# A three-layer graph attention kernel: exponentials, mask and leaky maximum, input features and the transposes of h at other chunks of the step

## Chip, cores and metric

One core of one Trainium2 chip runs the whole program. The metric is the device time of one execution in microseconds, as the median of several runs. TensorE is PE in the profile, VectorE is DVE, ScalarE is ACT, GpSimd is POOL, and SyncE, which issues most DMAs, is SP.

## The reference

The input x is 64 graphs of 128 nodes with 256 features; adj is a 0/1 matrix of 128 x 128 for each graph. The feed-forward part has 1024 hidden units.

```python
def layernorm(x, gamma, beta):
    mu = jnp.mean(x, axis=-1, keepdims=True)
    var = jnp.var(x, axis=-1, keepdims=True)
    return (x - mu) * jax.lax.rsqrt(var + EPS) * gamma + beta
...
h = jnp.maximum(_layernorm(x, axis=-1), 0.0)
mask = adjacency_matrix.astype(jnp.float32) + jnp.eye(n, dtype=jnp.float32) > 0
x = node_features                      # this h
for l in range(3):
    si = x @ attn_w[l, :d]
    sj = x @ attn_w[l, d:]
    scores = si[:, :, None] + sj[:, None, :] + attn_b[l]
    scores = jnp.where(scores >= 0, scores, 0.2 * scores)
    scores = jnp.where(mask, scores, -jnp.inf)
    attn = jax.nn.softmax(scores, axis=-1)
    agg = jnp.einsum('bij,bjd->bid', attn, x)
    h = layernorm(x + agg, g1[l], beta1[l])
    ff = jax.nn.gelu(h @ W1[l] + b1[l], approximate=False) @ W2[l] + b2[l]
    x = layernorm(h + ff, g2[l], beta2[l])
# output: the original x + the x of the last layer
```

## The kernel before

**Steps and chunks.** Four graphs (512 tokens) make an item; 16 items and 3 layers make 48 steps. A step has 8 chunks of 128 hidden units, `c` = 0 to 7. The first and last steps of a layer are written out; the others run in a loop of two steps a turn, where the values that semaphores are compared with are computed in registers. Layer 0 also has to read and normalise the input, which it does for the item four ahead while there is one.

**The order of work** is written by hand: each engine has one instruction list, a function `body(l, i, p)` that says what goes into which chunk, and it runs that list strictly in order. Engines meet only through semaphores. There is no planner. In a step, `n` is the item in its feed-forward part, `prev` the one before it (second layer norm), `nxt` the next one (softmax division, residual, first layer norm, transposes), `far` the one two ahead (attention matrix) and `last` the one three ahead (its scores). `new` is the input item four ahead.

**TensorE** in chunk c: six matmuls `w1` (L901) into U, a PSUM buffer of two banks, then `w2` (L926, twelve matmuls) of chunk c - 2 into F. Both multiply high and low halves in float32r. `transpose_h` (L885) turns the normalised rows of `nxt`, `transpose_e` (L869) the exponentials of `far`, and `aggregate` (L876) multiplies these with the features.

**ScalarE** in chunk c: `gelu` (L491 into G, L493 into Ghi), both from U. G has two buffers, so `gelu` of chunk c waits until the subtraction of chunk c - 2 has read G. Between these stand `exps` (L420, which needs another activation table than Gelu, so a table is loaded before and after it), `normalise1` (L456), `affine_h` (L466), `features` (L411, input), `copy_eT` (L450) and `add_si` (L433). ScalarE also issues the two small DMAs `store_sj` and `load_sj` that turn a column of scores into a row for all partitions.

**The subtraction** Glo = G - Ghi, `split_g`, is VectorE's (L654) for chunks 1 to 6 and GpSimd's (L362) for chunks 0 and 7. GpSimd's list is: `split_g` of chunk 0, `rstd1` (four small operations, L332 to L337, for `nxt`), `rstd` for `prev` and for the input (L324, L326), `split_h` (L357, two subtractions of 128x512 for `nxt`), in layer 2 `output` (L379, adds the original input to the finished rows of `prev`, 128x1024), and `split_g` of chunk 7.

**VectorE** has the rest: `reciprocal` (L626), `residual` (L636), `statistics1` and `aggregate1`, `dots` (L575), `residual2` (L676), `statistics2` (L682), `aggregate2` (L687), `centre2` (L693), `finish2` (L701), `h_rows` (L665, L667), `copy_s` (L607), the input's `statistics0`, `aggregate0`, `minus_mean` and `mask`, and `mask_leaky_max`: L614 masks, L618 is the leaky maximum, L621 the negative row maximum that `exps` needs.

```python
act.wait_ge(max_steps, 3 * (n + 1))      # exps waits for L621
...
pool.wait_ge(mv1_done, GPI * (n + 1))    # rstd1 waits for aggregate1
...
act.wait_ge(rs1_steps, 4 * n + 4)        # normalise1 waits for rstd1
...
pool.wait_ge(x_done, GPI * (n + 1))      # output waits for finish2
```

## Time and profile before

| | |
|---|---|
| median of 3 runs | 1387.15 us (1383.18 to 1387.34) |
| the profiled execution: time, span | 1387.07 us, 1385.3 us |
| PE busy | 1257.4 us, 91% |
| DVE busy | 1240.7 us, 90% |
| ACT busy | 1060.9 us, 77% |
| POOL busy | 533.8 us, 39% |
| mean granted TensorE clock | 0.989 |

The time of the profiled execution is 1.8 us above its span: what lies before the first and after the last instruction. Two engines are busy nine tenths of the time, and neither is busy all of it, so shares alone do not say which wait ends last. A busy time also includes time in which an instruction has been started but is held up; that is seen only by comparing its duration with other instances of the same operation. Steps are told apart by the first `transpose_h` matmul in each, which comes once a step.

### The profile page before, as it was taken

The numbers are of one execution on the slowest core, as the hardware profiler recorded it, in microseconds if no ns is written. First come the engines' busy times: TensorE is split into PE (matmuls) and PEld (weight loads), VectorE is DVE, ScalarE is ACT, GpSimd is POOL, SyncE is SP. The second block draws the span as 40 slices with busy tenths as digits, with TensorE's granted clock in tenths as the row PEclk, the third lists the DMA queues.
The fourth block names the chain that finished last, engine by engine and source line by source line (L and its number), as shares of the span: only waits on it lengthen the run. The fifth ranks groups of instructions, "written<-read, shape, count | busy, mean of one in ns | idle before, by whom it ended". The sixth has DMA issues, their size and how long they took to land.

```text
span 1385.3 us, 26720 instructions
## 1 busy us (share of the span) xinstructions
PE 1257.4 (91%) x7880; PEld 1115.3 (81%) x7880; DVE 1240.7 (90%) x2963; ACT 1060.9 (77%) x1950; POOL 533.8 (39%) x541
## 2 busy tenths in 40 slices
PE   1499998999999999999999999999999999999997
PEld 1388887888888888888888888888888887888896
DVE  5789989999899899988988998999999999999985
ACT  3678788788787888778777878788787878777863
POOL 3334333343343333333333333333443544454452
PEclk9999999999999999999999999999999999999999
DMA  6111110111210003000000000000111121112112
GB/s 183 53 32 40 54 32 30 30 38 43 67 43 8 17 9 111 17 8 8 8 15 8 8 8 15 9 9 17 39 39 38 45 68 38 42 43 67 38 32 77
DMA packets 58475, 51.32 MB, mean 37 GB/s; under 512 B 13616, under 2 KB 51376, under 8 KB 58416
## 3 DMA queue, kind: packets, MB, share of 16 engines
q1 hardware_dynamic: 44880, 38.17, 9.1%
q10 hardware_dynamic: 13536, 12.42, 3.1%
q8 instruction: 30, 0.49, 0.1%
q14 instruction: 29, 0.24, 0.1%
HBM read 42.09 MB, written 8.48 MB: 37 GB/s over the span
## 4 chain that ended last, share of the span: by engine, by line
PE 37%; DVE 30%; ACT 15%; issue 13%; DVEq 2%; DMA 1%; ACTq 1%; POOL 0%
PE F L926 17%; PE U L901 16%; DVE t L618 5%; DVE junk L575 5%; ACT t L433 4%; DVE st L643 4%; DVE st L682 3%; DVE t L614 3%; DVE F L676 3%; PE T L885 3%; DVE r L636 2%; ACT G L491 2%; ACT Ghi L493 2%; DVE Glo L654 2%; ACT eT L450 1%
## 5 line engine op out<-in xcount | busy, mean ns | idle before, releaser
L926 PE MATMUL F<-W2hi,Ghi 128*128 128x256 f32 x1536 | 448.6, 292 | 49.1 <-DVE Glo L654 44.9
L491 ACT ACTIVATE G<-U,b1c 128x512 f32<-128x512 f32 x384 | 265.1, 690 | 252.5 <-PE U L901 214.0
L926 PE MATMUL F<-W2lo,Ghi 128*128 128x256 f32 x1536 | 430.7, 280 | 0.0
L926 PE MATMUL F<-W2hi,Glo 128*128 128x256 f32 x1536 | 430.4, 280 | 0.0
L926 PEld LDWEIGHTS F<-W2hi,Ghi 128*128 128x128 f32 x1536 | 291.6, 190 | 80.0 <-DVE Glo L654 51.7
L926 PEld LDWEIGHTS F<-W2lo,Ghi 128*128 128x128 f32 x1536 | 291.9, 190 | 11.8
L926 PEld LDWEIGHTS F<-W2hi,Glo 128*128 128x128 f32 x1536 | 291.7, 190 | 0.0
L901 PE MATMUL U<-Hhi,W1hi 128*128 128x512 f32 x768 | 250.5, 408 | 28.9 <-ACT Ghi L493 28.9
L654 DVE TENSOR_TENSOR Glo<-G,Ghi 128x512 fp32r<-128x512 f32 x288 | 244.2, 862 | 26.7 <-ACT Ghi L493 23.7
L493 ACT ACTIVATE Ghi<-U,b1c 128x512 fp32r<-128x512 f32 x384 | 264.6, 689 | 0.0
L362 POOL TENSOR_TENSOR Glo<-G,Ghi 128x512 fp32r<-128x512 f32 x96 | 127.7, 1330 | 305.1 <-ACT Ghi L493 305.1
L901 PE MATMUL U<-Hlo,W1hi 128*128 128x512 f32 x768 | 241.8, 397 | 0.0
L901 PE MATMUL U<-Hhi,W1lo 128*128 128x512 f32 x768 | 241.7, 396 | 0.0
L357 POOL TENSOR_TENSOR Hlo<-hT,Hhi 128x512 fp32r<-128x512 f32 x96 | 177.9, 1869 | 163.5 <-ACT Hhi L466 158.0
L901 PEld LDWEIGHTS U<-Hlo,W1hi 128*128 128x128 f32 x768 | 146.0, 190 | 33.1
L901 PEld LDWEIGHTS U<-Hhi,W1lo 128*128 128x128 f32 x768 | 145.8, 190 | 32.7
L575 DVE SCALAR_TENSOR_TENSOR junk<-xs,rows 128x256 bf16<-128x256 f32 x384 | 143.4, 428 | 18.2 <-DVE st L643 11.8
L901 PEld LDWEIGHTS U<-Hhi,W1hi 128*128 128x128 f32 x768 | 118.1, 191 | 38.1 <-ACT Ghi L493 32.5
L324 POOL TENSOR_TENSOR ve<-mv,epsc 128x4 f32<-128x4 f32 x63 | 18.1, 287 | 242.8 <-DVE mv L687 196.6
L420 ACT ACTIVATE e<-t,negm 128x128 f32<-128x128 f32 x192 | 98.5, 515 | 11.1 <-DVE negm L621 10.5
L456 ACT ACTIVATE r<-r,nmr,rs 128x256 f32<-128x256 f32 x192 | 99.6, 606 | 6.0 <-POOL nmr L337 6.0
L876 PE MATMUL T<-xs,eT 128*128 (+1 forms) x384 | 95.4, 393 | 1.7 <-ACT eT L450 1.5
(67 smaller groups left out, 1845.0 us busy)
## 6 DMA issues: line engine op xcount, KB each, us to landing
xin<-in_x_dram SPq DMA_DIRECT2D x32, 512.0 KB, 3.8
t<-sj_dram ACTq DMA_DIRECT2D x46, 256.0 KB, 3.1
out_dram<-xs SPq DMA_DIRECT2D x15, 512.0 KB, 4.6
adjin<-in_adj_dram SPq DMA_DIRECT2D x16, 256.0 KB, 3.8
W1raw<-in_L_gnn_W_dram SPq DMA_DIRECT2D x3, 1024.0 KB, 7.4
W2raw<-in_L_gnn_W_dram SPq DMA_DIRECT2D x3, 1024.0 KB, 9.7
rows<-in_L_gnn_attn_w_dram SPq DMA_DIRECT2D x3, 256.0 KB, 5.1
rows<-in_L_gnn_g_dram SPq DMA_DIRECT2D x6, 128.0 KB, 4.7
```

Of the source, the lines that this page charges most:

```text
L357: nc.gpsimd.tensor_tensor(Hlo[p][:, k, :], hT[:, k, :], Hhi[p][:, k, :].bitcast(F32), ALU.subtract).then_inc(h_lo, 1)
L362: nc.gpsimd.tensor_tensor(Glo[c % 4][:, :], G[:, c % 2, :], Ghi[c % 4][:, :].bitcast(F32), ALU.subtract).then_inc(glo_pool, 1)
L420: nc.scalar.activation(e[:, q, :], t[:, :, q], ACT.Exp, bias=negm[:, q:q + 1], accum_out=den[:, q:q + 1]).then_inc(exp_done, 1)
L456: nc.scalar.activation(r[:, q, :], r[:, q, :], ACT.Identity, bias=nmr1[:, q:q + 1], scale=rs1[:, q:q + 1]).then_inc(n1_done, 1)
L491: nc.scalar.activation(G[:, c % 2, :], U[:, c % 2, :], ACT.Gelu, bias=b1c[:, l, c:c + 1]).then_inc(gelu_done, 1)
L493: nc.scalar.activation(Ghi[c % 4][:, :], U[:, c % 2, :], ACT.Gelu, bias=b1c[:, l, c:c + 1]).then_inc(gelu_done, 1)
L575: nc.vector.scalar_tensor_tensor(out=junk[:, k % 2, :], in0=xs[:, g, q, :], scalar=1.0, in1=row(l, a), op0=ALU.mult, op1=ALU.mult, accum_o ...
L618: nc.vector.scalar_tensor_tensor(out=t[:, :, :], in0=t[:, :, :], scalar=SLOPE, in1=t[:, :, :], op0=ALU.mult, op1=ALU.max).then_inc(max_ste ...
L654: nc.vector.tensor_tensor(Glo[c % 4][:, :], G[:, c % 2, :], Ghi[c % 4][:, :].bitcast(F32), ALU.subtract).then_inc(glo_ready, 1)
L876: last = nc.tensor.matmul(T[:, q // PER, (q % PER) * D:(q % PER + 1) * D], eT[:, q, :], xs[:, g, q, :], start=True, stop=True, skip_group_ ...
L901: last = nc.tensor.matmul(U[:, c % 2, :], w[:, k, cols], h[:, k, :], start=(at_ == 0), stop=(at_ == len(pairs) - 1))
L926: last = nc.tensor.matmul(F[:, p, b, d0:d0 + D], g[:, toks], w[:, c, :], start=(c == 0 and q % PER == 0 and at_ == 0), stop=(c == KH - 1 a ...
```

## The change

On ScalarE, `exps` moves from behind gelu 0 (for `far`) to behind gelu 7 of the step before (for `last`, the same item); `affine_h` moves from chunk 4 to chunk 3, the input's `features` from chunk 5 to chunk 4, `add_si` from chunk 6 to chunk 5. On TensorE, `transpose_h` moves from chunk 4 to chunk 3. On GpSimd, the two `rstd` change places. On VectorE, `reciprocal` goes to chunk 4 of the step before, `residual2` from chunk 0 to chunk 1, `statistics2` to chunk 2, `aggregate2`, `h_rows` and `copy_s` to chunk 3, `centre2` and `finish2` to chunk 4; `statistics0` goes to chunk 1, `aggregate0` and `minus_mean` to chunk 2, `mask` to chunk 4. `mask_leaky_max` is cut in two: `mask_scores` (L614) stands in chunk 5 and `leaky_max` (L618, L621) in chunk 6, where the whole stood in chunk 7. No operation is added or taken away. In the first step of all, `exps` and `reciprocal` for the item that the prologue has left open keep their old place. The hunks that replace the calls in VectorE's prologue by the two halves, one behind the other, are left out below.

```diff
--- before.py
+++ after.py
@@ -383,10 +383,10 @@
                 split_g(at(l, i, 0), 0)
                 if nxt is not None:
                     rstd1(nxt)
+                if input_group(l, i, 4) is not None:
+                    rstd(input_group(l, i, 4), mv0, in_mv, ve0, rs0, in_rs)
                 if prev is not None:
                     rstd(prev, mv2, mv2_done, ve2, rs2, rs2_steps)
-                if input_group(l, i, 4) is not None:
-                    rstd(input_group(l, i, 4), mv0, in_mv, ve0, rs0, in_rs)
                 if nxt is not None:
                     split_h(nxt, 1 - p)
                 if prev is not None and layer(l, i, -1) == L - 1:
@@ -515,7 +515,7 @@
                 n, nxt, far, last = at(l, i, 0), at(l, i, 1), at(l, i, 2), at(l, i, 3)
                 for c in range(KH):
                     gelu(n, l, c)
-                    if c == 0 and far is not None:
+                    if c == 0 and l == 0 and isinstance(i, int) and i == 0:
                         exps(far)
                     if c == 1:
                         if last_of_layer(l, i):
@@ -524,16 +524,19 @@
                             w2_hi_part(l, 4, 5)
                     if c == 2 and nxt is not None:
                         normalise1(nxt)
-                    if c == 3 and last is not None:
-                        store_sj(last, group(l, i, 3))
-                    if c == 4:
+                    if c == 3:
+                        if last is not None:
+                            store_sj(last, group(l, i, 3))
                         if nxt is not None:
                             affine_h(nxt, layer(l, i, 1), 1 - p)
+                    if c == 4:
                         if last is not None:
                             load_sj(last)
-                    if c == 5:
                         if input_group(l, i, 4) is not None:
                             features(input_group(l, i, 4))
+                    if c == 5:
+                        if last is not None:
+                            add_si(last, 1 - p)
                         if last_of_layer(l, i):
                             w1_hi_part(l + 1, 2, 5)
                         if first_of_layer(l, i):
@@ -541,13 +544,14 @@
                     if c == 6:
                         if far is not None:
                             copy_eT(far)
-                        if last is not None:
-                            add_si(last, 1 - p)
                         if last_of_layer(l, i):
                             w1_hi_part(l + 1, 5, 7)
-                    if c == KH - 1 and last_of_layer(l, i):
-                        w1_hi_part(l + 1, 7, KH)
-                        w2_hi_part(l + 1, 0, 4)
+                    if c == KH - 1:
+                        if last is not None:
+                            exps(last)
+                        if last_of_layer(l, i):
+                            w1_hi_part(l + 1, 7, KH)
+                            w2_hi_part(l + 1, 0, 4)
 
             steps(act, body)
             for q in range(1, GPI, 2):
@@ -606,7 +610,7 @@
                 after(dve, t_ready, GPI * (n - 1))
                 nc.vector.tensor_scalar(ssc[:, p, :], sij[:, g, 0:GPI], ab[:, l:l + 1], None, ALU.add).then_inc(s_copied, 1)
 
-            def mask_leaky_max(n, g, l):
+            def mask_scores(n, g, l):
 
                 if l == 0:
                     dve.wait_ge(mask_done, n + 1)
@@ -614,6 +618,9 @@
                 nc.vector.scalar_tensor_tensor(out=t[:, :, :], in0=masked[:, g, :, :].rearrange("p q j -> p j q"),
                                                scalar=-BIG, in1=t[:, :, :], op0=ALU.mult,
                                                op1=ALU.add).then_inc(max_steps, 1)
+
+            def leaky_max(n):
+
                 dve.wait_ge(max_steps, 3 * n + 1)
                 nc.vector.scalar_tensor_tensor(out=t[:, :, :], in0=t[:, :, :], scalar=SLOPE, in1=t[:, :, :],
                                                op0=ALU.mult, op1=ALU.max).then_inc(max_steps, 1)
@@ -750,21 +759,23 @@
             minus_mean(3)
             dve.wait_ge(cb_ready, 2)
             h_rows(0, 0, 0)
-            mask_leaky_max(2, 2, 0)
+            mask_scores(2, 2, 0)
+            leaky_max(2)
 
             def body(l, i, p):
                 n, nxt, far, last, prev = at(l, i, 0), at(l, i, 1), at(l, i, 2), at(l, i, 3), at(l, i, -1)
                 new = input_group(l, i, 4)
                 for c in range(KH):
-                    if c == 2 and prev is not None:
+                    if c == 3 and prev is not None:
                         dve.wait_ge(bn2, GPI * (prev + 1))
-                    if c == 3 and new is not None:
+                    if c == 2 and new is not None:
                         dve.wait_ge(in_bn, GPI * (new + 1))
                     if c not in POOL_CHUNKS:
                         split_g(n, c)
                     if c == 0:
+                        if l == 0 and isinstance(i, int) and i == 0:
+                            reciprocal(nxt)
                         if nxt is not None:
-                            reciprocal(nxt)
                             residual(nxt, group(l, i, 1))
                             statistics1(nxt)
                             dve.wait_ge(bn1, GPI * (nxt + 1))
@@ -778,44 +789,53 @@
                             dots(last, group(l, i, 3), layer(l, i, 3), range(1, GPI))
                         if first_of_layer(l, i):
                             w2_lo(l, 0, 4)
+                    if c == 1:
+                        if new is not None:
+                            statistics0(new)
                         if prev is not None:
                             residual2(prev, 1 - p)
+                    if c == 2:
+                        if new is not None:
+                            aggregate0(new)
+                        if prev is not None:
                             statistics2(prev, 1 - p)
-                    if c == 2:
-                        if prev is not None:
-                            aggregate2(prev)
-                            centre2(prev, group(l, i, -1), 1 - p, layer(l, i, -1))
-                        if new is not None:
-                            statistics0(new)
                         if last_of_layer(l, i):
                             w1_lo(l + 1, 0, 2)
                         if first_of_layer(l, i):
                             w2_lo(l, 4, 5)
-                    if c == 3:
-                        if new is not None:
-                            aggregate0(new)
-                            mask(new)
-                        if prev is not None:
-                            finish2(prev, group(l, i, -1), layer(l, i, -1))
-                    if c == 4:
                         if new is not None:
                             minus_mean(new)
+                    if c == 3:
+                        if prev is not None:
+                            aggregate2(prev)
                         if l == 1 and isinstance(i, int) and i == ITEMS - 1:
                             dve.wait_ge(cb_ready, L)
                         if nxt is not None:
                             h_rows(nxt, 1 - p, layer(l, i, 1))
                         if last is not None:
                             copy_s(last, group(l, i, 3), 1 - p, layer(l, i, 3))
+                    if c == 4:
+                        if far is not None:
+                            reciprocal(far)
+                        if prev is not None:
+                            centre2(prev, group(l, i, -1), 1 - p, layer(l, i, -1))
+                        if new is not None:
+                            mask(new)
+                        if prev is not None:
+                            finish2(prev, group(l, i, -1), layer(l, i, -1))
                     if c == 5:
                         if last_of_layer(l, i):
                             w1_lo(l + 1, 2, 5)
                         if first_of_layer(l, i):
                             w2_lo(l, 5, KH)
-                    if c == KH - 1:
+                        if last is not None:
+                            mask_scores(last, group(l, i, 3), layer(l, i, 3))
+                    if c == 6:
+                        if last is not None:
+                            leaky_max(last)
                         if l == 1 and isinstance(i, int) and i == ITEMS - 2:
                             add_rows(2)
-                        if last is not None:
-                            mask_leaky_max(last, group(l, i, 3), layer(l, i, 3))
+                    if c == KH - 1:
                         if last_of_layer(l, i):
                             w1_lo(l + 1, 5, 7)
 
@@ -951,7 +971,7 @@
                         w2(n, p, l, c - LAG, first)
                     elif prev is not None:
                         w2(prev, 1 - p, layer(l, i, -1), KH - LAG + c, False)
-                    if c == 4 and nxt is not None:
+                    if c == 3 and nxt is not None:
                         transpose_h(nxt)
 
             steps(pe, body)
```

## Rows read from the trace of the kernel before

**Rows 1.** Stretches cut at the first transpose_h; 11, 6, 11, 5 and 11 steps

```profile
core 0: us, PE busy (x) PEld busy (x) DVE busy (x) ACT busy (x) POOL busy (x), PEclk, DMA share, GB/s
75.22:394.84 319.62, 293.12 (x1806) 258.10 (x1805) 291.61 (x739) 255.66 (x474) 125.78 (x130) 0.97 0.14 43
394.84:555.76 160.92, 154.67 (x987) 137.69 (x985) 150.46 (x366) 133.27 (x246) 59.69 (x62) 1.00 0.11 33
555.76:856.52 300.76, 283.67 (x1807) 252.53 (x1806) 269.77 (x639) 233.72 (x430) 101.86 (x110) 1.00 0.03 10
856.52:989.67 133.15, 128.65 (x823) 114.63 (x822) 124.36 (x299) 110.08 (x203) 47.93 (x50) 1.00 0.04 11
989.67:1291.57 301.90, 284.00 (x1807) 252.83 (x1806) 287.21 (x640) 233.87 (x430) 132.80 (x121) 1.00 0.15 48
```

**Rows 2.** Timeline, PE, layer 1: start us, duration us, idle time before and its releaser

```profile
658.11 0.73 PE L901 MATMUL U<-Hhi,W1hi 128*128 128x512 f32 x2 [0.58 <-ACT Ghi L493]
...
660.86 0.38 PE L926 MATMUL F<-W2hi,Ghi 128*128 128x256 f32 x1 [1.09 <-DVE Glo L654]
```

**Rows 3.** Timeline, ACT, the same step

```profile
652.05 1.28 ACT L420 ACT_TABLE_LOAD   x1
...
656.79 0.69 ACT L491 ACTIVATE G<-U,b1c 128x512 f32<-128x512 f32 x1
657.38 0.68 ACT L493 ACTIVATE Ghi<-U,b1c 128x512 fp32r<-128x512 f32 x1
...
659.09 2.08 ACT L456 ACTIVATE r<-r,nmr,rs 128x256 f32<-128x256 f32 x4
661.05 0.68 ACT L491 ACTIVATE G<-U,b1c 128x512 f32<-128x512 f32 x1
```

**Rows 4.** Timeline, POOL, the same step

```profile
647.62 1.30 POOL L362 TENSOR_TENSOR Glo<-G,Ghi 128x512 fp32r<-128x512 f32 x1 [4.18 <-ACT Ghi L493]
...
655.68 0.20 POOL L332 TENSOR_TENSOR ve<-mv,epsc 128x4 f32<-128x4 f32 x1 [2.28 <-DVE mv L648]
...
657.51 0.20 POOL L337 TENSOR_TENSOR nmr<-nm,rs 128x4 f32<-128x4 f32 x1
```

**Rows 5.** Timeline, DVE, the same step

```profile
646.54 1.07 DVE L614 SCALAR_TENSOR_TENSOR t<-masked,t 128x512 f32<-128x512 f32 x1 [1.54 <-ACT t L433]
647.64 1.82 DVE L618 SCALAR_TENSOR_TENSOR t<-t 128x512 f32<-128x512 f32 x1
649.50 1.06 DVE L621 TENSOR_REDUCE negm<-t 128x4 f32<-128x512 f32 x1
650.48 0.17 DVE L626 RECIPROCAL rden<-den 128x4 f32<-128x4 f32 x1
...
660.13 1.27 DVE L654 TENSOR_TENSOR Glo<-G,Ghi 128x512 fp32r<-128x512 f32 x2
661.33 0.37 DVE L687 BATCH_NORM_AGGREGATE mv<-st 128x2 f32<-128x6 f32 x4
661.65 1.66 DVE L693 SCALAR_TENSOR_TENSOR xs<-F,mv,rows 128x256 f32 x4
...
663.83 1.66 DVE L701 SCALAR_TENSOR_TENSOR xs<-xs,rs,rows 128x256 f32 x4
...
666.01 1.22 DVE L665 TENSOR_TENSOR hres<-r,rows 128x1024 f32<-128x1024 f32 x1
...
668.40 1.26 DVE L607 TENSOR_SCALAR ssc<-sij,ab 128x4 f32 x1
669.73 1.70 DVE L654 TENSOR_TENSOR Glo<-G,Ghi 128x512 fp32r<-128x512 f32 x1
```

**Rows 6.** Timeline, DVE, a written-out step of layer 1

```profile
919.10 0.69 DVE L618 SCALAR_TENSOR_TENSOR t<-t 128x512 f32<-128x512 f32 x1
```

**Rows 7.** Timeline, POOL, layer 2

```profile
1160.03 2.85 POOL L379 TENSOR_TENSOR xs<-xs,xin 128x1024 f32 x1
```

**Rows 8.** Timeline, DVE, the same stretch of layer 2

```profile
1160.94 2.49 DVE L654 TENSOR_TENSOR Glo<-G,Ghi 128x512 fp32r<-128x512 f32 x1 [0.32 <-ACT Ghi L493]
```

**Rows 9.** One line of the kernel, L614: minimum, median and maximum duration in ns

```profile
L614 DVE SCALAR_TENSOR_TENSOR t<-masked,t x48: 1012/1060/1125, 18.9 to 1300.6; 128x512 f32<-128x512 f32 x32, 128x512 f32<-128x512 uint8 x16
```

More of the change, by code:

```diff
@@ L729, in _ @@
             mask(1)
-            mask_leaky_max(0, 0, 0)
+            mask_scores(0, 0, 0)
+            leaky_max(0)
             minus_mean(1)
@@ L741, in _ @@
             minus_mean(2)
-            mask_leaky_max(1, 1, 0)
+            mask_scores(1, 1, 0)
+            leaky_max(1)
             dots(2, 2, 0)
```

## The prediction

> **What bounds the kernel now.** I read the page's shares first, then the step periods, then one step engine by engine. The periods [rows 1] are 29.06 us in layer 0 while there is input to read (319.62 over 11 steps), 27.34 us in layer 1's loop (300.76 over 11), 27.45 us in layer 2's (301.90 over 11) and 26.82 and 26.63 us in the mostly written-out steps between (160.92 over 6, 133.15 over 5). In layer 1 PE stands idle twice a step [rows 2]: 0.58 us for a gelu that the exponentials hold up, and 1.09 us for a `split_g` that stands behind VectorE's long block of chunk 0. Without these two the step would be 27.34 - 0.58 - 1.09 = 25.7 us, which I take as what PE itself needs. DVE is busy 24.5 us of the 27.34 (269.77 over 11) and so is nearly a second bound.
>
> The durations on DVE show one thing more. The leaky maximum took 1.82 us [rows 5], while GpSimd's `split_g` had started 0.02 us ahead of it [rows 4]; in a step where it came first it took 0.69 us [rows 6]. `copy_s`, four columns, took 1.26 us and the `split_g` behind it 1.70, against 0.60 for each of the two at 660.13 [rows 5]. Behind `output`, in layer 2, a `split_g` took 2.49 us [rows 8]. So certain DVE operations stand still while GpSimd works on a large tile, and whoever comes first goes first.
>
> **The change part by part.** No operation is added. Both stalls of PE lose their cause: gelus 1 and 2 are no longer behind the exponentials, and `split_g` of chunk 1 no longer behind `residual2` and `statistics2`. That is worth up to 1.67 us a step. The two table loads around the exponentials stay.
>
> What is late next? `exps` now stands ahead of gelu 0 in ScalarE's list and needs the row maximum that VectorE finishes in chunk 6. That closes a loop. I count it in layer 1 from the end of L621.
>
> First half, off VectorE: 0.1 us until the table load (an estimate; 0 to 0.4), 4.74 from the table load to the gelu behind the exponentials (652.05 to 656.79), 1.27 for that pair of gelus (to 657.38 + 0.68) [rows 3]; then GpSimd's `split_g` of chunk 0, which stands ahead of `rstd1` in its list, 1.30 and 0.1 to start; `rstd1` 2.03 (655.68 to 657.71) [rows 4]; `normalise1`, behind gelu 2, 1.96 and 0.05 to start (659.09 to 661.05); gelu 3, 1.27 and 0.1 until `split_g` of chunk 3 starts [rows 3]. Together 12.9 us. In that time VectorE has the work that lies between 650.48 and 661.33 [rows 5], 10.85 us, so it idles about 2 us and nothing of it can be pulled forward past `split_g` 3.
>
> Second half, all on VectorE and without a gap: `split_g` 0.60, `aggregate2` 0.32 (661.33 to 661.65), `h_rows`, `copy_s` and the next `split_g` 5.42 (666.01 to 671.43, with the standstills that `split_h` causes, as its place among them is the same), `reciprocal` 0.2, `centre2` and `finish2` 1.6 each, `split_g` 0.60, `mask_scores` 1.10, `split_g` 0.60, then leaky maximum and row maximum, 2.92 if GpSimd is ahead (647.64 to 650.56) [rows 5] and 1.78 if not (0.72 + 1.06) [rows 5, 6]. Together 15.0 or 13.8. The other moves (`add_si`, `features`, the mask, `transpose_h`, `affine_h`, both `rstd`) cost nothing here: the t row's DMA is issued while gelu 4 waits, ScalarE and PE reach these places before VectorE does, and if that cover went, each microsecond of `add_si` past `split_g` 5 would lengthen the loop by one.
>
> The loop is thus 27.9 or 26.7 us. Who is first? Gelu 7 waits for `split_g` 5 (G has two buffers): 0.7 us of that operation, 1.27 of gelus and 0.1 later GpSimd asks, 2.1 us after `split_g` 5 began; the leaky maximum would begin 0.60 + 1.10 + 0.60 = 2.3 us after it. GpSimd is ahead by 0.2 us, unless PE makes gelu 7 later. I take three steps in four as blocked: 27.6 us.
>
> Layer 1's loop: (27.6 - 27.34) x 11 = +2.9. Written-out steps have no register work, so I take 27.3 for them: (27.3 - 26.82) x 6 = +2.9.
>
> Layer 2: `output` waits for `finish2`, which now ends in front of `split_g` 5 and `mask_scores`, in the part without a gap; before, it fell where VectorE waited 1.54 us for t anyway [rows 5], which is why layer 2's period was only 0.1 us longer than layer 1's. `output` starts when `split_g` 5 ends. How long it holds: between 1.8 us (2.49 - 0.69) [rows 6, 8] and 2.85 [rows 7]; its row also holds the wait for the operation ahead of it, so I take 2.3. What it holds up first is `mask_scores`. L614 never took more than 1.125 us [rows 9], so no row shows it held up; but no row has it behind a large GpSimd tile either, and operations of its form (L618, two tiles in SBUF) are held up [rows 5]. I take it as held up: 27.9 + 2.3 = 30.2 us, with GpSimd's `split_g` 7 queued behind `output` and so always ahead of the leaky maximum. If it is not held up, `mask_scores` hides 1.0 of it: 29.2. For 11 steps: (30.2 - 27.45) x 11 = +30.3. Of the five steps between the layers four are of the plain kind, (27.3 - 26.63) x 4 = +2.7, and one has an `output`, +3.3.
>
> The Trainium skill, page "SBUF — State Buffer", section "SBUF: two separate sides", gives a rule for such a pair: the port pair that the two engines share is a lock, held for a whole instruction, taken by a VectorE operation with two SBUF inputs against a GpSimd operation that reads SBUF, and the loser stops entirely. By it `mask_scores` is held up (30.2); by L614's row alone it is not (29.2), 11 us less over layer 2. The standstills in the rows agree with the rule.
>
> Layer 0: DVE's input work is 26.51 - 24.52 = 2.0 us a step [rows 1]. The part ahead of `split_g` 3 falls into the 2 us of idling, `mask` does not, and `minus_mean` waits for GpSimd; between 0 and 2.0 I take 1.3: 28.9 us, (28.9 - 29.06) x 11 = -1.8.
>
> Sum: -1.8 + 2.9 + 2.9 + 2.7 + 3.3 + 30.3 = +40. The profiled execution took 1387.07 us, 0.1 us under the median of the runs, so 1427 us.
>
> **Rivals.** First, on the other side, the loop does not close: GpSimd's tiles fall where VectorE does operations that are not held up (PSUM inputs, statistics), the second half is 11.5 us, and PE sets the step at 25.7. For: both stalls are removed, and `centre2` and `statistics2` lie near. Against: `h_rows`, `copy_s` and `split_g` 4 follow `affine_h` as before. It decides once the second half is under 25.7 - 12.9 = 12.8 us. Time: -1.6 x 11 - 1.1 x 6 - 0.9 x 5 - 1.7 x 11, and about -2 x 11 in layer 0: 1387 - 69 = 1318.
>
> Second, the loop is there but the leaky maximum is always first and `mask_scores` runs beside `output`: 26.7 in layer 1 (-7), 28.0 in layer 0 (-12), written-out steps about as before, layer 2 between 28.0 (+6) and 29.2 (+19): 1374 to 1387. For: 0.2 us decides it. Against: VectorE's `split_g` 5 sets the time of both.
>
> Third, the clock. PE now stands still once a step, for 27.6 - 25.7 = 2 us, in layer 2 for over 4, in place of two shorter stops. In layer 0 the granted clock was 0.97 against 1.00 in the other stretches [rows 1], so it does fall to its lower level (1.2 of 2.4 GHz) there. If it fell in every step, the matmuls ahead of gelu 3 would come later by what I estimate as 0.9 us, for some 30 steps: 1427 + 27 = 1454, up to 1480 with the upper bounds.
>
> **How the numbers follow.** Forecast 0.59, first rival 0.17, second 0.16 (0.06 faster, 0.07 the same, 0.03 slower), third 0.08. About 0.3% is what a measurement of this kernel can tell from no change. That gives 0.23 faster, 0.07 same, 0.70 slower. The range is 1374 to 1460: its low end takes in the second rival, its high end the upper bounds of the forecast (0.4 at the start of the loop, every step blocked, 2.85 for `output`, all of layer 0's 2.0) and part of the third; the first is left out.
>
> **What would show it.** Right: ScalarE waits for L621 ahead of the exponentials in most steps; PE's longest wait is for gelu 0, in front of `w1` of chunk 2; a layer 2 step is over 2 us longer than a layer 1 step, with `mask_scores` or the `split_g` behind it lengthened beside `output`. Wrong: no such wait, PE idle under 1 us a step, layer 2 like layer 1; or a first half much shorter than 12.9 us, which would mean that `normalise1` does not wait for GpSimd.

## The result and the profile after

The changed kernel takes 1314.09 us (median of 4 runs, 1313.63 to 1314.33) against 1386.8 us before (median of 4 runs): 0.9481 of it, 95% interval 0.9464 to 0.9497. The prediction, 1427 us with a range down to 1374, had the wrong sign. What came is, in layers 0 and 1, its first rival (the loop does not close and PE sets the step), priced at 1318 us with a chance of 0.17. That this price is so near is in part luck: it had about -22 us in layer 0 and -18.7 in layer 2, where -39.2 and -3.1 were measured.

The windows of the changed kernel, cut as in [rows 1], show where the time went:

```profile
core 0: us, PE busy (x) PEld busy (x) DVE busy (x) ACT busy (x) POOL busy (x), PEclk, DMA share, GB/s
73.31:353.77 280.46, 279.87 (x1806) 251.48 (x1805) 272.49 (x730) 254.05 (x472) 128.89 (x128) 1.00 0.16 49
353.77:507.86 154.09, 152.30 (x987) 137.91 (x986) 143.57 (x365) 134.26 (x247) 67.51 (x62) 1.00 0.11 35
507.86:785.72 277.86, 277.86 (x1807) 252.96 (x1806) 251.07 (x639) 235.73 (x430) 120.13 (x110) 1.00 0.04 11
785.72:914.32 128.60, 126.81 (x822) 114.96 (x821) 119.34 (x298) 110.73 (x203) 55.31 (x50) 1.00 0.04 11
914.32:1213.10 298.78, 282.31 (x1807) 252.58 (x1805) 284.62 (x638) 233.53 (x429) 158.16 (x121) 1.00 0.16 49
```

| stretch | forecast, us | measured, us | step now, us |
|---|---|---|---|
| layer 0, 11 steps | -1.8 | -39.2 | 25.50 |
| 6 steps between | +2.9 | -6.8 | 25.68 |
| layer 1, 11 steps | +2.9 | -22.9 | 25.26 |
| 5 steps between | +6.0 | -4.6 | 25.72 |
| layer 2, 11 steps | +30.3 | -3.1 | 27.16 |

With -1.9 us ahead of the first stretch and +5.4 behind the last, these make the 73.1 us by which the span fell (1385.3 to 1312.2). In layer 1 PE is busy for the whole stretch, 277.86 of 277.86: there the step is PE's own, and the forecast's 25.7 for it was 0.4 too high. DVE's busy time there fell from 269.77 to 251.07 with the same 639 instructions: 1.7 us a step less standing still. Layer 0's granted clock is 1.00, in place of 0.97 [rows 1]. Only layer 2 keeps a loop, at 27.2 us where 30.2 was forecast.

The ACT timeline of the changed kernel in a step of layer 2, to be held against [rows 3]:

```profile
1061.95 0.68 ACT L493 ACTIVATE Ghi<-U,b1c 128x512 fp32r<-128x512 f32 x1
1062.65 1.28 ACT L420 ACT_TABLE_LOAD   x1
1066.70 0.52 ACT L420 ACTIVATE e<-t,negm 128x128 f32<-128x128 f32 x1 [2.76 <-DVE negm L628]
...
1068.85 1.28 ACT L491 ACT_TABLE_LOAD   x1
1070.15 0.69 ACT L491 ACTIVATE G<-U,b1c 128x512 f32<-128x512 f32 x1
```

The waits of the changed kernel in layer 2's window, and below them PE's stop in the same step, from its timeline:

```profile
ACT e L420 <- DVE negm L628: 29.8, 11, 2.8
```

```profile
1071.46 0.74 PE L921 MATMUL U<-Hhi,W1hi 128*128 128x512 f32 x2 [1.59 <-ACT Ghi L493]
```

In layer 2 ScalarE waits for the row maximum ahead of the exponentials in each of the 11 steps (29.8 us), and PE then waits for gelu 0, as forecast. In layer 0 the wait for the maximum is short (5.1 us in 8 of 11 steps), and in layer 1 there is none. But even in layer 2 the load of the exponential table is not behind that wait: it ran at 1062.65, straight behind gelu 7, and ScalarE then stood idle for 2.76 us until the maximum came. From the end of the maximum to gelu 0 are 3.5 us (1066.66 to 1070.15), not 4.84.

The DVE timeline of the changed kernel in a step of layer 1, to be held against [rows 5], and below it GpSimd's of the same step, against [rows 4]:

```profile
659.95 0.69 DVE L661 TENSOR_TENSOR Glo<-G,Ghi 128x512 fp32r<-128x512 f32 x1 [1.08 <-ACT Ghi L493]
...
660.85 1.19 DVE L672 TENSOR_TENSOR hres<-r,rows 128x1024 f32<-128x1024 f32 x1
662.08 1.23 DVE L674 TENSOR_TENSOR hres<-hres,rows 128x1024 f32<-128x1024 f32 x1
663.22 0.23 DVE L611 TENSOR_SCALAR ssc<-sij,ab 128x4 f32 x1
664.03 0.69 DVE L661 TENSOR_TENSOR Glo<-G,Ghi 128x512 fp32r<-128x512 f32 x1 [0.58 <-ACT Ghi L493]
...
664.73 1.63 DVE L700 SCALAR_TENSOR_TENSOR xs<-F,mv,rows 128x256 f32 x4
666.27 2.34 DVE L708 SCALAR_TENSOR_TENSOR xs<-xs,rs,rows 128x256 f32 x4
...
670.75 0.69 DVE L625 SCALAR_TENSOR_TENSOR t<-t 128x512 f32<-128x512 f32 x1
671.47 1.11 DVE L628 TENSOR_REDUCE negm<-t 128x4 f32<-128x512 f32 x1
```

```profile
661.01 1.09 POOL L324 TENSOR_TENSOR ve<-mv,epsc 128x4 f32<-128x4 f32 x1 [4.50 <-DVE mv L694]
662.18 1.99 POOL L326 TENSOR_TENSOR rs<-ve,mhalf 128x4 f32<-128x4 f32 x1
664.14 3.00 POOL L357 TENSOR_TENSOR Hlo<-hT,Hhi 128x512 fp32r<-128x512 f32 x2
...
672.08 1.29 POOL L362 TENSOR_TENSOR Glo<-G,Ghi 128x512 fp32r<-128x512 f32 x1 [4.94 <-ACT Ghi L493]
```

`copy_s` takes 0.23 us in place of 1.26, and the `split_g` behind it 0.69 in place of 1.70. The reason lies on GpSimd. Its timeline in the kernel before, in the step of [rows 4]:

```profile
662.05 1.01 POOL L326 TENSOR_TENSOR rs<-ve,mhalf 128x4 f32<-128x4 f32 x1
667.28 3.60 POOL L357 TENSOR_TENSOR Hlo<-hT,Hhi 128x512 fp32r<-128x512 f32 x2 [4.22 <-ACT Hhi L466]
```

There the second layer norm's `rstd` was done early, and `split_h` ran beside `copy_s` and `split_g` 4 (668.40 to 671.43). Now `aggregate2` stands just ahead of `h_rows`, so the two four-column operations of that `rstd` run beside `h_rows` (660.85 to 663.31) and are themselves held up. `split_h`, behind them in the list, comes only at 664.14, when `copy_s` is done and `split_g` 4 has begun (664.03), and falls beside `centre2`. `finish2` pays 0.7 of it. The leaky maximum takes 0.69 us, because GpSimd's `split_g` 7 starts 1.3 us after it.

### The profile page after: what moved, and what is told of

It reads as the page before. It is cut to its first block, busy times and chain, and to the rows that moved or that the text cites. A ratio compares the mean times of both kernels' runs of the same rounds, so it can differ in the third digit from the quotient of the medians.

```text
span 1312.2 us, 26720 instructions
## 1 busy us (share of the span) xinstructions
PE 1232.7 (94%) x7880; PEld 1109.3 (85%) x7880; DVE 1183.9 (90%) x2963; ACT 1063.5 (81%) x1950; POOL 603.7 (46%) x541
## 4 chain that ended last, share of the span: by engine, by line
PE 51%; issue 20%; POOL 10%; DVE 8%; ACT 7%; DMA 1%; ACTq 1%; DVEq 0%; POOLq 0%; SPq 0%
PE F L946 23%; PE U L921 22%; PE T L896 4%; POOL xs L379 3%; POOL Glo L362 2%; PE T L905 2%; ACT G L491 2%; DVE xs L708 2%; POOL rs L335 1%; DVE xs L700 1%; ACT Ghi L493 1%; POOL Hlo L357 1%; ACT Hhi L466 1%; DMA xin<-in_x_dram 1%; PE T L889 1%
## 5 line engine op out<-in xcount | busy, mean ns | idle before, releaser
L946 PE MATMUL F<-W2hi,Ghi 128*128 128x256 f32 x1536 | 444.1, 289 | 3.7 <-DVE W2lo L721 2.9
L362 POOL TENSOR_TENSOR Glo<-G,Ghi 128x512 fp32r<-128x512 f32 x96 | 141.2, 1471 | 407.4 <-ACT Ghi L493 407.4
L661 DVE TENSOR_TENSOR Glo<-G,Ghi 128x512 fp32r<-128x512 f32 x288 | 225.7, 784 | 75.9 <-ACT Ghi L493 75.7
L921 PE MATMUL U<-Hhi,W1hi 128*128 128x512 f32 x768 | 245.1, 401 | 23.7 <-ACT Ghi L493 23.7
L579 DVE SCALAR_TENSOR_TENSOR junk<-xs,rows 128x256 bf16<-128x256 f32 x384 | 186.9, 541 | 18.9 <-DVE st L650 11.8
L324 POOL TENSOR_TENSOR ve<-mv,epsc 128x4 f32<-128x4 f32 x63 | 54.5, 866 | 223.3 <-DVE mv L694 178.4
L921 PEld LDWEIGHTS U<-Hhi,W1hi 128*128 128x128 f32 x768 | 117.0, 189 | 27.2 <-ACT Ghi L493 20.4
L357 POOL TENSOR_TENSOR Hlo<-hT,Hhi 128x512 fp32r<-128x512 f32 x96 | 136.3, 1439 | 6.1 <-ACT Hhi L466 6.0
L326 POOL TENSOR_TENSOR rs<-ve,mhalf 128x4 f32<-128x4 f32 x63 | 109.3, 1735 | 4.9
```

The source lines that it names most:

```text
L324: nc.gpsimd.tensor_tensor(ve[:, :], mv[:, :, 1], epsc[:, :], ALU.add).then_inc(steps_sem, 1)
L326: nc.gpsimd.tensor_tensor(rs[:, :], ve[:, :], mhalf[:, :], ALU.pow).then_inc(steps_sem, 1)
L357: nc.gpsimd.tensor_tensor(Hlo[p][:, k, :], hT[:, k, :], Hhi[p][:, k, :].bitcast(F32), ALU.subtract).then_inc(h_lo, 1)
L362: nc.gpsimd.tensor_tensor(Glo[c % 4][:, :], G[:, c % 2, :], Ghi[c % 4][:, :].bitcast(F32), ALU.subtract).then_inc(glo_pool, 1)
L579: nc.vector.scalar_tensor_tensor(out=junk[:, k % 2, :], in0=xs[:, g, q, :], scalar=1.0, in1=row(l, a), op0=ALU.mult, op1=ALU.mult, accum_o ...
L661: nc.vector.tensor_tensor(Glo[c % 4][:, :], G[:, c % 2, :], Ghi[c % 4][:, :].bitcast(F32), ALU.subtract).then_inc(glo_ready, 1)
```

## Experiments

The ratios below are to the kernel before, run beside each; in brackets the 95% interval. "Steps" are the us of one step in layers 0, 1 and 2, from windows cut as above (after: 25.50, 25.26, 27.16).

**The table load.** The first run adds a one-column gelu inside `exps`, behind its waits; its output is used by nothing, and it puts the table load behind the row maximum:

```
+        scr = sb("scr", [P, GPI])
...
                 after(act, rden_ready, n)
+                nc.scalar.activation(scr[:, 0:1], negm[:, 0:1], ACT.Gelu)
                 for q in range(GPI):
```

> The changed kernel with one Gelu of a single column in front of the exponentials that reads the row maximum, so that the table load for Exp can no longer run ahead of the wait for it. It adds about 0.2 us of ScalarE. Theory (the table load is hidden ahead of the wait, which made the first half of the loop 11.65 us instead of the 12.9 forecast): layer 2's loop grows by about 1.3 to 1.5 us a step, 27.2 to 28.6 (11 steps, +15 us); in layers 0 and 1 the loop of 24.3 becomes 25.7 against PE's 25.3, +0.3 to 0.5 us a step for about 30 steps (+9 to +15): 1336 to 1346. Rival (the wait for the maximum doesn't end last, PE sets the step everywhere and the load is hidden in any case): under 1322.

Measured: 1370.1 us, 0.9876 (0.9858 to 0.9894); steps 25.98, 25.87, 29.85. The direction is the theory's, but the size is 56 us over the changed kernel where 22 to 32 had been expected, about half of the excess in layer 2 (29.5 us there in place of 15). The ACT timeline of this run in layer 2, a stop of PE in the same step, and two windows (layer 2, and 4 us at the end of that stop):

```profile
1074.25 0.20 ACT L420 ACTIVATE scr<-negm 128x1 f32<-128x1 f32 x1 [3.86 <-DVE negm L630]
1074.46 1.28 ACT L422 ACT_TABLE_LOAD   x1
```

```profile
1080.52 0.73 PE L923 MATMUL U<-Hhi,W1hi 128*128 128x512 f32 x2 [2.76 <-ACT Ghi L495]
```

```profile
937.99:1266.29 328.30, 297.31 (x1805) 265.64 (x1806) 277.16 (x638) 238.31 (x442) 161.18 (x121) 0.96 0.15 44
...
1080.00:1084.00 4.00, 3.48 (x15) 3.10 (x16) 2.85 (x7) 2.89 (x5) 3.30 (x5) 0.73 0.00 0
```

The load now follows the wait. In addition the granted clock, 1.00 in layer 2 of the changed kernel, is 0.96 here and 0.73 in the 4 us shown: behind PE's stop of 2.76 us for gelu 0 part of the time is at the lower of the two levels, 1.2 GHz. Of layer 2's 29.5 us 15.0 are PE's own busy time (282.31 to 297.31). That is the effect of the prediction's third rival, reached at a step of 29.9 us; the 0.9 us a step that it put on the effect rests on no row.

What let the load run early? The trace of the changed kernel has the wait for the row maximum at the ACTIVATE, behind the load. `exps` also waits for the reciprocal, and the idea is that this wait comes ahead of the load. So the second run moves nothing but that reciprocal, 0.17 us of work, back to chunk 0:

```
                     if c == 0:
-                        if l == 0 and isinstance(i, int) and i == 0:
-                            reciprocal(nxt)
                         if nxt is not None:
+                            reciprocal(nxt)
...
                     if c == 4:
-                        if far is not None:
-                            reciprocal(far)
```

> The changed kernel with the reciprocal of the softmax sum back at the start of chunk 0, behind the row maximum on VectorE, where it stood before (0.17 us of VectorE's work either way). Theory (the Exp table load stands behind those semaphore waits that are instructions of their own, the reciprocal's among them, and only ahead of the wait for the maximum; so it ran early because the change made the reciprocal early): ScalarE's table load now waits for the reciprocal in most steps, the first half of the loop is 1.3 us or more longer, layer 1 at 25.8 to 26.3, layer 2 at 28.5 to 30.5, the whole 1345 to 1380. Rival (the place of the reciprocal costs only its own 0.17 us): 1311 to 1322, and no wait of the table load for the reciprocal.

Measured: 1371.63 us, 0.9892 (0.9875 to 0.9908); steps 26.11, 26.08, 29.86. Its ACT timeline in layer 2:

```profile
1016.34 1.28 ACT L420 ACT_TABLE_LOAD   x1 [4.10 <-DVE rden L633]
1017.64 0.53 ACT L420 ACTIVATE e<-t,negm 128x128 f32<-128x128 f32 x1
```

The load again stands behind a wait that VectorE ends late, here that for the reciprocal, and the theory held in each of its numbers. 57 us of the 73 gained hang on the place of this one small operation; the clock is in this too (0.96 in layer 2, and PE's busy time there 294.75 us against 282.31).

The third run takes the kernel before and moves `exps` alone:

```
-                    if c == 0 and far is not None:
+                    if c == 0 and l == 0 and isinstance(i, int) and i == 0:
                         exps(far)
...
+                    if c == KH - 1 and last is not None:
+                        exps(last)
```

> The kernel before, with only the exponentials moved: behind gelu 7 for the item three ahead (in the first step also behind gelu 0, as in the changed kernel). Theory (the move pays only with VectorE's work spread, because the row maximum comes too late otherwise and ScalarE waits for it in front of gelu 0): ScalarE waits for L621 in most steps, layer 1's step between 25.8 and 27.4 us, 1345 to 1390. Rival (the move alone takes both stalls of PE away): layer 1 at 25.3 to 25.6, under 1335.

Measured: 1443.27 us, 1.0409 (1.0391 to 1.0426); steps 30.12, 28.75, 28.82; slower than either side had said. Its ACT timeline in layer 1:

```profile
644.78 1.28 ACT L420 ACT_TABLE_LOAD   x1 [3.20 <-DVE rden L628]
```

There the reciprocal stands behind the whole of the row maximum, so the load is late in every step (133.9 us of such waits in 46 steps). The row maximum itself is late as well, since it still stands in chunk 7. So moving the exponentials is a loss of 56 us by itself, and a gain with all the rest of the change in place (25 us, by the run that puts them back, below). The early reciprocal without VectorE's other moves was not run.

**Where `split_h` falls.** In GpSimd's list `split_h` goes ahead of the second layer norm's `rstd` (the two `if` blocks of `body` swapped):

```
+                if nxt is not None:
+                    split_h(nxt, 1 - p)
                 if prev is not None:
                     rstd(prev, mv2, mv2_done, ve2, rs2, rs2_steps)
-                if nxt is not None:
-                    split_h(nxt, 1 - p)
```

> The changed kernel, but in GpSimd's list split_h stands ahead of the rstd for the second layer norm. Theory (split_h was harmless in the changed kernel because that rstd stood in front of it and was itself slowed by h_rows, which pushed split_h beside centre2): split_h again falls beside h_rows, copy_s and split_g 4, copy_s goes from 0.22 to about 1.2 us and split_g 4 or h_rows lengthens by about 1 us; finish2 may also wait for the later rstd. Layer 2's loop grows by 1.0 to 1.5 us (+11 to +17 us), layer 1's goes from 24.3 to about 25.5 (0 to +0.4 us a step): 1322 to 1345. Rival (the place of split_h doesn't matter, VectorE has the room): 1311 to 1318 and copy_s still at 0.2 us.

Measured: 1337.09 us, 0.9641 (0.9624 to 0.9658); steps 26.24, 25.26, 28.30. Its DVE timeline in layer 2, and below it the POOL timeline:

```profile
1012.58 2.22 DVE L674 TENSOR_TENSOR hres<-hres,rows 128x1024 f32<-128x1024 f32 x1
1014.72 1.26 DVE L611 TENSOR_SCALAR ssc<-sij,ab 128x4 f32 x1
```

```profile
1012.42 3.53 POOL L357 TENSOR_TENSOR Hlo<-hT,Hhi 128x512 fp32r<-128x512 f32 x2 [5.92 <-ACT Hhi L466]
```

The standstills of [rows 5] are back (`copy_s`, median 0.22 us in the changed kernel, 1.25 here), and the theory held. The `rstd` that this edit makes later is not what costs the time: `finish2` does not wait for it (it starts at 1018.13, straight behind `centre2`). Layer 1 does not notice, since its loop has room up to PE's 25.26.

**Both together.** The loop of the prediction had both features, the late load and the standstills of `split_h`; the fifth run has both edits.

> The changed kernel with both things put back that the forecast took for granted: the table load behind the wait for the row maximum (a Gelu of one column in front of it, 0.2 us) and split_h ahead of the second layer norm's rstd. Theory (the forecast's loop was right in kind, and these two terms, 1.3 and about 1.5 us, are what it had wrong): layer 1's loop is no longer under PE's 25.3 us but at 13.2 + 13.8 to 15.0 = 27.0 to 28.2, layer 2's at 30 or more, the whole 1385 to 1440, the range of the forecast. Rival (the terms don't add, there is other slack in the changed order): layer 1 under 26.3 us, 1340 to 1375.

Measured: 1402.17 us, 1.0103 (1.0086 to 1.012); steps 26.73, 26.62, 30.21. The time is as expected, layer 1's step between the two sides (27.0 to 28.2 by the theory, under 26.3 by the rival). The prediction had 26.7 for layer 1's loop with the leaky maximum not held up (its median is 0.69 us here, so it was not) and 30.2 for layer 2. Windows of this run, layers 1 and 2:

```profile
533.75:826.57 292.82, 287.04 (x1804) 254.86 (x1804) 253.48 (x638) 237.13 (x441) 120.21 (x110) 1.00 0.04 10
...
964.60:1296.87 332.27, 299.85 (x1805) 268.12 (x1806) 286.52 (x638) 238.17 (x442) 155.05 (x121) 0.94 0.14 44
```

So the loop was right in kind, and two of its terms make the sign. Layer 2's 30.21 is no evidence for its sum: the clock there is 0.94, and the single steps lie between 25.7 and 32.4 us.

**`output` in layer 2.** GpSimd's list puts `output` behind `split_g` 7, but for the last step:

```
-                if prev is not None and layer(l, i, -1) == L - 1:
+                final = l == L - 1 and isinstance(i, int) and i == ITEMS - 1
+                if final:
                     output(prev, group(l, i, -1))
                 split_g(at(l, i, 0), KH - 1)
+                if not final and prev is not None and layer(l, i, -1) == L - 1:
+                    output(prev, group(l, i, -1))
```

> The changed kernel, but GpSimd's output stands behind its split_g of chunk 7 (the last step excepted). Theory (layer 2's step of 27.2 us against 25.3 in layer 1 comes from VectorE standing still for output, 2.1 us in split_g 6, and then for split_g 7, 1.1 us in the leaky maximum): output now falls beside residual and statistics1, which were not seen held up, so layer 2's step falls to 25.3 to 25.6 us, 11 steps of 1.6 to 1.9 us: 1314 becomes 1293 to 1297. Rival (layer 2 is longer because of its DMAs, or any place for output holds VectorE up as much): 1308 or more, the step still over 26.8.

Measured: 1291.47 us, 0.9307 (0.9291 to 0.9324), the fastest of all versions, 0.983 of the changed kernel and 1.5 us under the range of the theory; steps 25.56, 25.26, 25.26. Its window of layer 2, and below it a line of its POOL timeline there:

```profile
914.44:1192.30 277.86, 277.86 (x1806) 252.95 (x1805) 251.18 (x639) 235.59 (x430) 146.34 (x121) 1.00 0.17 52
```

```profile
1054.66 2.40 POOL L379 TENSOR_TENSOR xs<-xs,xin 128x1024 f32 x1
```

Layer 2 is now layer 1 to the hundredth, so all of its 1.9 us a step was `output` and what is queued behind it. How it acts in the changed kernel, by the DVE timeline in layer 2 and below it the POOL timeline:

```profile
1060.04 1.08 DVE L618 SCALAR_TENSOR_TENSOR t<-masked,t 128x512 f32<-128x512 f32 x1
1061.05 2.81 DVE L661 TENSOR_TENSOR Glo<-G,Ghi 128x512 fp32r<-128x512 f32 x1
1063.78 1.78 DVE L625 SCALAR_TENSOR_TENSOR t<-t 128x512 f32<-128x512 f32 x1
```

```profile
1059.81 3.50 POOL L379 TENSOR_TENSOR xs<-xs,xin 128x1024 f32 x1 [1.76 <-DVE xs L708]
1063.26 1.75 POOL L362 TENSOR_TENSOR Glo<-G,Ghi 128x512 fp32r<-128x512 f32 x1
```

`mask_scores` (L618) keeps its 1.08 us, although `output` starts ahead of it; `output` is the longer for it (3.50 us against 2.40 above), and what it holds up is the `split_g` behind (2.81) and, through `split_g` 7, the leaky maximum (1.78).

Can `mask_scores` be held up at all? This run is the kernel before with an extra GpSimd tile of 128x1024 in layer 1, started as the last of the four additions that `mask_scores` waits for is under way (the lines that make the tile `bigout` and the semaphore `s_big` are left out):

```
+                if l == 1:
+                    pool.wait_ge(t_ready, GPI * at(l, i, 3) + 3)
+                    after(pool, s_big, at(l, i, 0) - ITEMS)
+                    wide = ident[:, :].unsqueeze(1).broadcast_to([P, 8, P])
+                    nc.gpsimd.tensor_tensor(bigout[:, :, :], wide, wide, ALU.add).then_inc(s_big, 1)
                 split_g(at(l, i, 0), KH - 1)
```

> The kernel before; in layer 1 GpSimd also adds two tiles into a scratch tile of 128x1024, started when three of the four add_si are done, so that it runs before mask_scores (L614) begins. The time says nothing. If mask_scores is held up by a large GpSimd tile, its duration in layer 1 goes from 1.07 to 2 us or more; if it is not, it stays at 1.07 and the leaky maximum (L618) behind it is held up instead, to 1.8 us or more, and the same way each step.

The DVE timeline of this run in layer 1, and below it the POOL timeline:

```profile
657.68 2.38 DVE L621 SCALAR_TENSOR_TENSOR t<-masked,t 128x512 f32<-128x512 f32 x1 [1.55 <-ACT t L440]
```

```profile
657.28 1.89 POOL L400 TENSOR_TENSOR bigout<-ident 128x1024 f32<-128x1024 f32 x1 [2.76 <-ACT t L440]
```

It can: 2.38 us (the median of layer 1's 11 steps too) against the 1.06 of [rows 9]. The time, 1423.15 us in one execution, says nothing, as work was added. The Trainium skill, page "SBUF — State Buffer", section "SBUF: two separate sides", says that the engine which starts first has the shared ports for a whole instruction, and this agrees. Why `mask_scores` passed an `output` that had started first isn't settled. `output`'s 3.50 us against 2.40 suggests that it stood waiting while its record had begun, behind a `split_g` of VectorE that was still running (1059.44 to 1060.12); that is argued, not shown. It can go the other way: in one step of the run that puts the transposes back (below), `output` went first and `mask_scores` was held up as the prediction had it. The DVE timeline there, and below it the POOL timeline:

```profile
943.32 3.17 DVE L618 SCALAR_TENSOR_TENSOR t<-masked,t 128x512 f32<-128x512 f32 x1
```

```profile
943.07 2.58 POOL L379 TENSOR_TENSOR xs<-xs,xin 128x1024 f32 x1 [1.35 <-DVE xs L708]
```

In that run's other ten steps of layer 2 `output` also starts about 0.25 us ahead, and `mask_scores` takes 1.10 to 1.12 us.

**The other parts, one at a time.** The exponentials back behind gelu 0, all else as changed:

```
-                    if c == 0 and l == 0 and isinstance(i, int) and i == 0:
+                    if c == 0 and far is not None:
                         exps(far)
...
-                        if last is not None:
-                            exps(last)
```

> The changed kernel with the exponentials back behind gelu 0 (for the item two ahead), all else as changed. Theory (both halves of the change are needed: with the exponentials between gelus 0 and 1 PE waits for gelu 1 again, 0.6 to 0.9 us a step): layers 0 and 1 go from 25.3 to 26.0, about +22 us, while layer 2 may gain up to 1 us a step because the loop through the exponentials opens: 1322 to 1340. Rival (spreading VectorE's work gives all of the gain, the place of the exponentials none): 1300 to 1316.

Measured: 1339.03 us, 0.9652 (0.9635 to 0.967); steps 26.76, 26.35, 26.37; PE's wait for gelus is back (32.3 us in 43 waits of its weight loads, against 20.4 in 12 in the changed kernel). The theory held, though the cost, 1.3 and 1.1 us a step in layers 0 and 1, is above the 0.6 to 0.9 that it gave. Layer 2 gains by it (26.37 against 27.16), for there the loop through the exponentials is gone.

`residual2` and `statistics2` back in chunk 0, ahead of `split_g` 1:

```
+                        if prev is not None:
+                            residual2(prev, 1 - p)
+                            statistics2(prev, 1 - p)
                     if c == 1:
...
-                        if prev is not None:
-                            residual2(prev, 1 - p)
                     if c == 2:
...
-                        if prev is not None:
-                            statistics2(prev, 1 - p)
```

> The changed kernel with residual2 and statistics2 back in chunk 0, ahead of split_g 1. Theory (these two, 2.6 us, were not what made split_g 1 late: VectorE reaches chunk 0 some 2.5 us sooner now because the leaky maximum stands in chunk 6): layers 0 and 1 within 0.3 us of 25.3 to 25.5, layer 2 unchanged, 1312 to 1325. Rival (PE's second stall came from their place): PE waits for split_g 1 again, 0.5 to 1.1 us a step, 1335 to 1365.

Measured: 1350.81 us, 0.974 (0.9718 to 0.9761); steps 27.08, 25.49, 28.26. The time is in the rival's range, not in the theory's. PE's wait for `split_g` is back (38.0 us in 31 waits of its weight loads), as the rival had it, but in layers 0 and 2 rather than in layer 1, where it costs 0.2 a step.

`transpose_h` and `affine_h` back at chunk 4, on PE and ScalarE:

```
+                    if c == 4:
                         if nxt is not None:
                             affine_h(nxt, layer(l, i, 1), 1 - p)
-                    if c == 4:
...
-                    if c == 3 and nxt is not None:
+                    if c == 4 and nxt is not None:
                         transpose_h(nxt)
```

> The changed kernel with transpose_h and affine_h in chunk 4 again. Theory (their place decides when split_h runs: a chunk later it falls beside finish2 and split_g 5): layer 1 25.3 to 25.8, layer 2 0.3 to 1 us longer, 1316 to 1340. Rival (no part of the gain, VectorE and ScalarE have room): 1311 to 1317.

Measured: 1331.49 us, 0.9602 (0.9586 to 0.9618); steps 27.00, 25.23, 26.97. The time lies in the theory's range, but not by its mechanism: layer 2 isn't longer. The cost lies in layer 0 alone, 1.5 us a step. PE's waits in that layer's window:

```profile
PE T L896 <- ACT eT L450: 16.6, 11, 1.5
```

`aggregate` (L896) waits 1.5 us a step for ScalarE's `copy_eT`, against 0.2 us in all 11 steps of the changed kernel. In layer 0 ScalarE now has `affine_h` and the input's `features` in the same chunk; that this makes `copy_eT` late is argued. The prediction had said that this move costs nothing and gave it no gain either.

## Why the prediction was wrong

**The first half of the loop.** The step that failed is "0.1 us until the table load ... 4.74 from the table load to the gelu behind the exponentials". It took the load to stand behind the wait. [rows 3] and [rows 5] can't show that: the maximum had come at 650.56, and the load ran at 652.05, straight behind gelu 0, so nothing waited there. With `reciprocal(far)` in chunk 4 the load is done before the maximum comes: 1.3 us less, 11.65 in place of 12.9 (in the layer 2 step above, from the maximum at 1066.66 to `split_g` 3 at 1078.31). `normalise1` still waits for GpSimd, so the first half is not short for the reason that the prediction offered. The move of the reciprocal stands in the prediction as 0.2 us of work; undoing it costs 57 us.

**The second half.** The other is "5.42 (666.01 to 671.43, with the standstills that `split_h` causes, as its place among them is the same)". VectorE's order there is the same, but GpSimd reaches `split_h` later: 3.79 us now (660.85 to 664.64, 0.58 of it a wait for the gelu), and 0.7 more on `finish2`. From `split_g` 3 at 659.95 to the end of the row maximum at 672.58 are 12.63 us against 15.0, with the leaky maximum not held up (1.8 in place of 2.92): gelu 7 came later than its wait for `split_g` 5 alone would let it.

**The deciding point.** With the first half as it is in layer 2, where ScalarE waits, and the second as it is in layer 1, the loop would be 11.65 + 12.63 = 24.3 us. It doesn't close in layer 1, PE's 25.26 being more. The prediction had named 12.8 us for the second half as the point from which this decides; the trace passes it by 0.2, with 1.3 in hand from the first half. With PE at 25.26 in place of 25.7 the point would be 12.4, and the second half alone misses it; the run that puts the load behind the wait bears this out, with 25.87 in layer 1. Each failed term by itself would have left a gain (1370 and 1337 us, by the two runs that restore them); both together give 1402 us, inside the range.

**Layer 2.** The mechanism was right, and only the size was off: `output` and the `split_g` queued behind it hold VectorE up, by 2.1 us on `split_g` 6 (2.81 - 0.69) and 1.1 on the leaky maximum, not on `mask_scores`. The second half there is 15.54 us, 2.9 more than layer 1's 12.63, where the prediction took 2.3 for `output`; and with 11.65 that makes the period of 27.2. The two halves are cut at the same points and so always add up to it; that it is a loop is shown by ScalarE's wait for the maximum in each of the 11 steps.

**Layer 0.** The largest miss is here, -39.2 us where -1.8 was forecast. The prediction took the loop's 27.6 us and added 1.3 for the additional VectorE work; the step is PE's there too, 25.5, and VectorE has room for that work. PE's waits in this window of the kernel before:

```profile
PE F L926 <- DVE Glo L654: 20.0, 11, 2.0
PE U L901 <- ACT Ghi L493: 6.2, 11, 0.7
```

These are the two stalls of [rows 2], which the prediction priced from layer 1 at up to 1.67 us a step; in layer 0 they were 2.4. Both are gone. The rest of the 39.2 is PE's busy time, 13.3 us less (293.12 to 279.87) at a granted clock of 1.00 in place of 0.97 (in layer 1, at 1.00 before and after, it fell by 5.8, so not all of this is the clock's). The prediction asked what the clock could cost, but not what it could give back. The runs that undo one part cost 1.3 to 1.6 us a step each in layer 0 (26.76, 27.08, 27.00), so no single one of them makes its 39 us.

**What held.** Both stalls of [rows 2] are gone; layer 2 is about 2 us longer than layer 1, and there ScalarE waits for the row maximum and PE for gelu 0. The prediction had these two waits in most steps of all layers.

## What to carry to other kernels

A forecast that rests on a loop hardly above the next bound (27.9 against 25.7 here) depends on each of its terms, so every term carried over from the old trace has to be asked whether its neighbours are still beside it: a standstill belongs to two engines' positions, and both can move. A table load is work that may be done ahead of its ACTIVATE's wait: here it ran ahead of the one for the maximum, but not ahead of the one for the reciprocal. So ask which waits stand ahead of it, and make what those wait for early, however small it is. And a large GpSimd tile goes beside VectorE operations that aren't seen to be held up: moving `output` there was worth another 23 us.

## What was not expected of the hardware

- Four-column operations of GpSimd were held up by VectorE, too: the `rstd` power beside `h_rows` took 1.99 us (median 1.99 in the changed kernel, 1.01 before). The small operation pays, and by being late shields those behind it.
- The load of a table was over 2.76 us before the ACTIVATE behind it got the data that it waited for, and took its usual 1.28 us.
